# Reordering the first pair's transfers, and one routing stage, in a gated cross-attention and mixture-of-experts kernel

**Trace summary.** One profiled execution on the slowest core, in us unless ns is written; L12 is line 12 of the kernel. 1 busy time (PEld: TensorE's weight loads), 2 busy tenths in 40 slices (PEclk: granted clock), 3 DMA queues, 4 the chain that ended last, 5 costly groups with the idle time before them and its releaser, 6 DMA issues.

```text
span 1412.4 us, 44413 instructions
## 1 busy us (share of the span) xinstructions
PE 1262.8 (89%) x17040; PEld 954.2 (68%) x17040; DVE 978.8 (69%) x2468; ACT 653.6 (46%) x1652; POOL 763.4 (54%) x637
## 2 busy tenths in 40 slices
PE   7689979998998999799899989988997999999991
PEld 6467758876865877576678767765876666666660
DVE  5367846887678688757886786787776466666661
ACT  4345523544344345334443543444343357777670
POOL 3444534654456565255565545555334347878773
PEclk9989999999999999999999999999999999999995
DMA  6372541110101211010111101112000659999984
GB/s 211 108 211 93 164 80 37 30 35 22 33 22 37 56 34 34 20 39 22 28 53 47 33 22 39 27 26 61 20 26 19 160 126 222 228 224 222 211 189 91
DMA packets 124796, 118.70 MB, mean 84 GB/s; under 512 B 37576, under 2 KB 114604, under 8 KB 124604
## 3 DMA queue, kind: packets, MB, share of 16 engines
q1 hardware_dynamic: 108027, 98.54, 25.7%
q0 software_dynamic: 15696, 16.74, 7.0%
q10 hardware_dynamic: 880, 0.82, 0.2%
HBM read 83.35 MB, written 32.66 MB: 82 GB/s over the span
## 4 chain that ended last, share of the span: by engine, by line
PE 39%; DVE 26%; issue 11%; DMA 8%; SPq 6%; ACT 4%; POOL 4%; DVEq 1%; POOLq 0%; ACTq 0%
PE ps L1245 24%; PE ps L1343 11%; DVE ps L1024 6%; DMA moe_sum<-eo,xe 4%; DVE pt L1083 3%; ACT probs L785 3%; POOL pt_lo L623 2%; DVE neg_max L1039 2%; PE ps L1504 2%; DVE ps L1066 2%; DVE ut_lo L1075 2%; DVE row_inv L1055 2%; SPq L462 1%; DMA wd<-in_ed_t 1%; DMA raw<-in_ctx_rows 1%
## 5 line engine op out<-in xcount | busy, mean ns | idle before, releaser
L623 POOL TENSOR_TENSOR pt_lo<-pt,pt_hi 128x1536 bf16<-128x1536 f32 (+1 forms) x104 | 311.4, 2994 | 340.9 <-ACT pt_hi L765 336.8
L1245 PE MATMUL ps<-pt_hi,c_hi 128*128 128x256 f16 (+1 forms) x1152 | 323.1, 280 | 41.2 <-DVE ut_lo L1075 41.1
L1245 PE MATMUL ps<-pt_hi,c_lo 128*128 128x256 f16 (+1 forms) x1152 | 322.5, 280 | 0.0
L1245 PE MATMUL ps<-pt_lo,c_hi 128*128 128x256 bf16 (+1 forms) x1152 | 322.4, 280 | 0.0
L785 ACT ACTIVATE probs<-ps,neg_max 128x361 f32<-128x361 f32 x400 | 219.5, 562 | 221.9 <-DVE neg_max L1039 221.9
L1343 PE MATMUL ps<-ct_hi,q_hi 128*32 128x361 f16 x3200 | 265.1, 321 | 22.6 <-ACT probs L785 18.7
L1083 DVE STREAM_TRANSPOSE pt<-probs 128x1536 f32<-128x1536 f32 (+1 forms) x104 | 176.8, 1700 | 139.4 <-POOL pt_lo L623 87.1
L1343 PE MATMUL ps<-ct_lo,q_hi 128*32 128x361 bf16 x3200 | 264.1, 319 | 0.0
L1343 PE MATMUL ps<-ct_hi,q_lo 128*32 128x361 f16 x3200 | 263.9, 319 | 0.0
L765 ACT ACTIVATE pt_hi<-pt 128x1536 f16<-128x1536 f32 (+1 forms) x104 | 148.8, 1430 | 194.8 <-DVE pt L1083 194.8
L708 POOL DMA_INDIRECT moe_sum<-eo,xe x128 | 196.5, 1535 | 63.5 <-issue 36.8
(11 more groups left out here) (173 smaller groups left out, 2495.4 us busy)
## 6 DMA issues: line engine op xcount, KB each, us to landing
wgu<-in_egu_t SPq DMA_DIRECT2D x64, 352.0 KB
xn_rows<-row SPq DMA_DIRECT2D x15, 802.5 KB
raw<-in_ctx_rows SPq DMA_DIRECT2D x376, 32.0 KB, 1.7
raw<-in_ctx_cols SPq DMA_DIRECT2D x64, 180.5 KB, 2.3
xe<-xn_rows SPq DMA_DIRECT2D x64, 150.6 KB
wd<-in_ed_t SPq DMA_DIRECT2D x64, 88.0 KB
wd<-in_ed_t SPq DMA_DIRECT2D x64, 64.0 KB
n_hi<-in_wv_t SPq DMA_DIRECT2D x2, 1024.0 KB, 6.3
```

What stands on the lines that cost most here:

```text
L623: nc.gpsimd.tensor_tensor(pt_lo[g % 2][:, :, off:off + m], pt[:, :, 0:m], pt_hi[g % 2][:, :, off:off + m], ALU.subtract).then_inc(s_plo, 1)
L1245: ins = nc.tensor.matmul(dst, l, r, start=first and n == 0, stop=last and n == len(steps) - 1)
```

**Old kernel.**

| what | value |
|---|---|
| median of 3 runs | 1415.03 us |
| the profiled execution | 1414.01 us |
| its span | 1412.4 us |
| TensorE (PE) busy | 1262.8 us, 89% |
| VectorE (DVE) busy | 978.8 us, 69% |
| GpSimd (POOL) busy | 763.4 us, 54% |
| ScalarE (ACT) busy | 653.6 us, 46% |
| read from and written to HBM | 83.35 MB, 32.66 MB |

**Reference program.**

```python
# attention: 16 heads of 128
q = (layernorm(x) @ Wq).reshape(b, sq, H, HD) * HD ** -0.5
k = (ctx @ Wk).reshape(b, skv, H, HD)
v = (ctx @ Wv).reshape(b, skv, H, HD)
attn = softmax(einsum('bqhd,bkhd->bhqk', q, k))
x = x + tanh(g_xattn) * (einsum('bhqk,bkhd->bqhd', attn, v).reshape(b, sq, H * HD) @ Wo)
# experts: slots in token order, at most C = 150 for one expert
h = layernorm(x).reshape(-1, D)
topk_w, topk_idx = top_k(softmax(h @ gate_w.T), 6)          # then divided by their sum
pos = arange(A) - offsets[se]                               # place among the expert's tokens
buf = zeros((E, C, D)).at[se, pos_c].add(where(valid, h[st], 0))
eo = einsum('ecf,edf->ecd', silu(buf @ w_gate) * (buf @ w_up), w_down)
y = zeros_like(h).at[st].add(eo[se, pos_c] * sw * valid) + shared_swiglu(h)
x = x + tanh(g_ffn) * y
```

**Modification.**

- In the first context's load, the first halves of Wv and Wo are issued behind the row pieces, not between them, and the first two pieces of the second context ahead of them.
- The clearing of the table of rows takes the token marks of empty slots along: they are written into the source row by GpSimd, one row of a half expert for each of 75 partitions. The five transfers of marks, and the wait for all clearing ahead of them, go. There are 16 parts for rows and 4 for sums, one after each of the first four pieces and two after later ones.
- The second context's pieces are split in steps 3 to 15 of the first pair (`FIRST_PIECE_AT`), before in steps 1 to 14.
- In the drain, routing stage 10 (positions) of the pair's first batch is done by VectorE in step 25, ahead of `turn_over`, and no longer in step 26.

```diff
--- before.py
+++ after.py
@@ -63,8 +63,7 @@
 SHARED_UP = (5, 6, 4)
 SHARED_DOWN = (7, 2)
 DUMP = E * CAP
-SUMP = 95
-assert (NTOK + CAP) % SUMP == 0 and DUMP == 128 * SP_
+SUMR = -(-(NTOK + CAP) // 256) * 256
 RW = D + 1 + E
 UN = 8
 
@@ -214,10 +213,14 @@
     return sum(PIECE_LOADS[k % 2:k + 1:2])
 
 
-ROW_PARTS, MARK_PARTS = 15, PIECES - 15
-assert SP_ % ROW_PARTS == 0 and CAP % MARK_PARTS == 0
+ROW_PARTS, SUM_PARTS = 8, 2
+ZEROS = SC * ROW_PARTS + 2 * SUM_PARTS
+ZERO_AT = {k: [k] if k < 4 else [2 * k - 4, 2 * k - 3] for k in range(ZEROS // 2 + 2)}
+assert E % ROW_PARTS == 0 and SUMR % (128 * SUM_PARTS) == 0 and sum(map(len, ZERO_AT.values())) == ZEROS
 PIECE_AT = {0: {}, 1: {}}
+FIRST_PIECE_AT = {}
 for _k in range(PIECES):
+    FIRST_PIECE_AT.setdefault(3 + _k if _k < CT_PIECES else 10 + (_k - CT_PIECES) // 2, []).append(_k)
     PIECE_AT[0].setdefault(15 + _k // 2, []).append(_k)
     PIECE_AT[1].setdefault(1 + _k if _k < CT_PIECES else 9 + (_k - CT_PIECES) // 2, []).append(_k)
 SCALE_AT = {at + 1: j for j, at in ROUTE_AT.items()}
@@ -230,7 +233,7 @@
 
     xn_rows = nc.dram_tensor("xn_rows", [DUMP + NTOK * TOPK, RW], F32, kind="Internal").ap()
 
-    moe_sum = [nc.dram_tensor(f"moe_sum{n}", [NTOK + CAP, D], F32, kind="Internal").ap() for n in range(2)]
+    moe_sum = [nc.dram_tensor(f"moe_sum{n}", [SUMR, D], F32, kind="Internal").ap() for n in range(2)]
     x1_rows = nc.dram_tensor("x1_rows", [B, S, D], F32, kind="Internal").ap()
     xnt_cols = nc.dram_tensor("xnt_cols", [128, DC, NTOK], F32, kind="Internal").ap()
 
@@ -278,7 +281,6 @@
         KS = 4
         hotpos = sb(stack, "hotpos", [128, KS, E])
         row_t = hotpos[:].rearrange("p k e -> p (k e)")[:, 0:DC * S].rearrange("p (c t) -> p c t", c=DC)
-        empty = hotpos[:].rearrange("p k e -> p (k e)").bitcast(U32)[0:E, 0:CAP]
         mask = sb(stack, "mask", [128, E], BF16)
         seen = sb(stack, "seen", [128, E], BF16)
         ones = sb(stack, "ones", [128, S], BF16)
@@ -383,7 +385,7 @@
         s_split, s_chi = sem("s_split"), sem("s_chi")
         s_pads, s_seen = sem("s_pads"), sem("s_seen")
 
-        s_z, s_zero, s_mark = sem("s_z"), sem("s_zero"), sem("s_mark")
+        s_z, s_zero = sem("s_z"), sem("s_zero")
         s_xin = [sem("s_xin0"), sem("s_xin1")]
         s_res, s_gw, s_fw, s_xnt = sem("s_res"), sem("s_gw"), sem("s_fw"), sem("s_xnt")
 
@@ -470,10 +472,10 @@
             context(0, range(2, CT_PIECES))
             half = H // 2
             rows8 = lambda w, n: w[n * half * HD:(n + 1) * half * HD, :].rearrange("(h p) d -> p h d", p=HD)
+            context(0, range(CT_PIECES, PIECES))
+            context(1, range(2))
             sp.dma_start(wv_raw[:, 0:half], rows8(wv_t, 0)).then_inc(s_wn, 16)
-            context(0, range(CT_PIECES, CT_PIECES + KC // 2))
             sp.dma_start(wo_raw[:, 0:half], rows8(wo, 0)).then_inc(s_wn, 16)
-            context(0, range(CT_PIECES + KC // 2, PIECES))
             sp.wait_ge(s_wused, 2)
             sp.dma_start(wv_raw[:, half:H], rows8(wv_t, 1)).then_inc(s_wn, 16)
             sp.dma_start(wo_raw[:, half:H], rows8(wo, 1)).then_inc(s_wn, 16)
@@ -483,27 +485,23 @@
 
             def zero_part(k):
 
-                if k < ROW_PARTS:
-                    part = slice(k * SP_ // ROW_PARTS, (k + 1) * SP_ // ROW_PARTS)
-                    sp.dma_start(xn_rows[0:DUMP].rearrange("(p r) d -> p r d", p=128)[:, part],
-                                 row[:, 0:1].to_broadcast([128, SP_ // ROW_PARTS, RW])).then_inc(s_zero, 16)
+                n, k = divmod(k, SC)
+                if n < ROW_PARTS:
+                    experts = slice(n * E // ROW_PARTS, (n + 1) * E // ROW_PARTS)
+                    sp.dma_start(xn_rows[0:DUMP].rearrange("(e h q) d -> h q e d", h=SC, q=SP_)[k, :, experts],
+                                 row[0:SP_, k:k + 1].to_broadcast([SP_, E // ROW_PARTS, RW])).then_inc(s_zero, 16)
                 else:
-                    part = slice((k - ROW_PARTS) * CAP // MARK_PARTS, (k - ROW_PARTS + 1) * CAP // MARK_PARTS)
-                    sp.dma_start(xn_rows[0:DUMP, D:D + 1].rearrange("(p r) d -> p (r d)", p=E)[:, part], empty[:, part].bitcast(F32),
-                                 allow_slow_non_contiguous=True).then_inc(s_mark, 16)
-
-            def zero_sums(n):
-                sp.dma_start(moe_sum[n].rearrange("(p r) d -> p r d", p=SUMP),
-                             row[0:SUMP, 0:1, 0:D].to_broadcast([SUMP, (NTOK + CAP) // SUMP, D])).then_inc(s_zero, 16)
+                    n -= ROW_PARTS
+                    part = slice(n * SUMR // 128 // SUM_PARTS, (n + 1) * SUMR // 128 // SUM_PARTS)
+                    sp.dma_start(moe_sum[k].rearrange("(p r) d -> p r d", p=128)[:, part],
+                                 row[:, 0:1, 0:D].to_broadcast([128, SUMR // 128 // SUM_PARTS, D])).then_inc(s_zero, 16)
 
             sp.wait_ge(s_z, 2)
             for k in range(PIECES):
-                context(1, [k])
-                if k == ROW_PARTS:
-                    sp.wait_ge(s_zero, 16 * ROW_PARTS)
-                    for n in range(2):
-                        zero_sums(n)
-                zero_part(k)
+                if k >= 2:
+                    context(1, [k])
+                for part in ZERO_AT.get(k, []):
+                    zero_part(part)
             with sp.Fori(1, PAIRS) as i:
                 for j in range(2):
                     context(2 * i + j)
@@ -583,8 +581,9 @@
             chain(nc.gpsimd.memset(ident[:], 0.0))
             nc.gpsimd.affine_select(out=ident[:], in_=ident[:], compare_op=ALU.not_equal, fill=1.0, base=0,
                                     pattern=[[-1, 128]], channel_multiplier=1).then_inc(s_ident, 1)
-            nc.gpsimd.memset(row[:, 0], 0.0).then_inc(s_z, 1)
-            nc.gpsimd.iota(empty, [[1, CAP]], base=NTOK, channel_multiplier=0).then_inc(s_z, 1)
+            chain(nc.gpsimd.memset(row[:], 0.0))
+            for h in range(SC):
+                nc.gpsimd.iota(row[:].bitcast(U32)[:, h, D:D + 1], [[1, 1]], base=NTOK + h * SP_, channel_multiplier=1).then_inc(s_z, 1)
             chain(nc.gpsimd.memset(c_hi[:, :, KC - 1, :], 0.0))
             chain(nc.gpsimd.memset(c_lo[:, :, KC - 1, :], 0.0))
 
@@ -678,7 +677,7 @@
                     for at, a in events_at(s, first):
                         if a in DISPATCH_AT and not (s >= STEPS and DISPATCH_AT[a] == 1):
                             dispatch(2 * (i + at) + DISPATCH_AT[a], DISPATCH_AT[a])
-                    for k in PIECE_AT[1].get(s, []):
+                    for k in (FIRST_PIECE_AT if first else PIECE_AT[1]).get(s, []):
                         split(2 * i + 1, 1, k, not first)
                     for k in [] if last else PIECE_AT[0].get(s, []):
                         split(2 * i + 2, 0, k, True)
@@ -956,8 +955,7 @@
                 if stage_no == 0:
 
                     if isinstance(b, int) and b == 0:
-                        dve.wait_ge(s_zero, 16 * (ROW_PARTS + 2))
-                        dve.wait_ge(s_mark, 16 * MARK_PARTS)
+                        dve.wait_ge(s_zero, 16 * ZEROS)
                         dve.wait_ge(s_const, 7)
                     after(s_yfree, b + 2)
                     link(nc.vector.bn_stats(stats[0:S, 0], x1_pair[0:S, j]))
@@ -1109,11 +1107,13 @@
                             scaled(i + at, *PV[a][0:2])
                     for at, a in events_at(s, first):
                         for j, stage_no in routing_at(a, s >= STEPS):
-                            if stage_no > 0:
+                            if stage_no > 0 and not (s >= STEPS and stage_no == 10):
                                 route(2 * (i + at) + j, stage_no, j)
                     for at, a in events_at(s, first):
                         if a in SUM_AT:
                             sums(i + at, *SUM_AT[a])
+                    if last and s == STEPS - 1:
+                        route(2 * i, 10, 0)
                     if s < STEPS:
                         turn_over(i, s)
                     for at, a in events_at(s, first):
```

**Forecast.** TensorE was taken to set the pace outside its waits, so time won in them is won in the whole. Terms of 5.5, 11 and 5 us sum to 21.5, giving 1393.5 us from 1415.03, range 1384 to 1406.

**Effect.** Change in run time: -1.1%.

The kernel after takes 1398.46 us, the median of 5 runs (1394.90 to 1405.16), against 1414.25 us of the kernel before measured beside it: a ratio of 0.9890, with a 95% interval of 0.9869 to 0.9911. That is about 16 us less. The profiled execution is the fastest of the five, 1394.90 us, and its span is 19.1 us shorter than the one of before (1393.3 instead of 1412.4 us), some 3 us more than the medians differ.

The account below looks back on a forecast made before the run.

Parts of the forecast that it names:

- second term: First pair: with marks inside the clearing rows and clearing issued early, nearly all of TensorE's 8.7 us wait and 2.9 us slower clock go; 11 us.
- first term: First context's load: with context issued ahead of weights, two late pieces come sooner and TensorE's 12.9 us wait shrinks; 5.5 us.
- third term: Last pair: position stage read one step earlier, so TensorE's early heads no longer wait 5.8 us for it; 5 us.
- way to a slower kernel: Clearing transfers from 75 partitions and four weight transfers crowd, holding up context pieces or first weight products; 1425 us, slower 0.04.

**Why the prediction was nearly right in time, and only in part about the cause.**

The forecast was 1393.5 us, 1384 to 1406; 1398.46 was measured. Direction and range held. The sum of 21.5 us was too large: the two traces show 16.6 us for its three terms, 3.1 for the first context's load, 9.9 for the clearing in the first pair, and 3.7 in the drain. Marks of time are the starts of `pt_lo`, which GpSimd computes once a step, 104 times in all.

**The main cause, which the prediction did not see.** The larger part of the gain in the first pair comes from the number of partitions from which the two tables of sums are cleared. The forecast laid the 16.46 us wait of GpSimd on all that stood in SyncE's queue: fifteen clearing parts, the wait for them, the sums and five mark transfers. The sums are on that list, but their shape is not, and the gain was expected from moving the marks and issuing the clearing early. This step failed. With only the marks moved into the clearing rows, the kernel took 1414.05 us (0.998 of before, interval reaching 1.0008) and TensorE still waited 7.3 us. With only the sums cleared from 128 partitions instead of 95, and marks and wait kept, it took 1405.67 us (0.9905 of before), and TensorE's wait fell from 8.7 to 0.2 us. With sums from 95 partitions in the kernel after, TensorE waited 6.7 us there, for 2.4 in the kernel after. From the 11th to the 21st `pt_lo` the shape alone wins 11.1 us, the rest of the change without the shape 4.4, and both together 9.9. The trace has the reason: transfers from 95 partitions ran at 120 GB/s and a DMA share of 0.34, those from 128 at 340 GB/s and a share just over 1. The two rates stand to each other nearly as the two shares do, so the DMA engines moved data about as fast while they were busy, but were busy for a third of the time on average. The new clearing also changed this shape, in one line of an assertion and one of a view, and the forecast read past it. What misleads is where the time shows in the queue: the first mark transfer takes 8.15 us to issue, but that time belongs to the sums ahead of it.

The Trainium skill, page "DMA: Bandwidth & Descriptors", section "Why a DMA increments its semaphore by 16 and not by 1", states that a transfer is spread over the largest number of engines, at most 16, that divides the slowest dimension of both its sides. By that rule 95 partitions (5 times 19) get 5 engines and 128 get 16; the share of 0.31 that follows is an estimate by that page, and the trace's 0.34 agrees.

**The size of the second term.** 11 us were counted, 9.9 came. TensorE's 8.7 us and the slower clock behind them (0.91 in 32 us) did go. That the number came out so near is in good part luck: without the shape, which the forecast did not reckon with, 4.4 us came. A part of the gain is lost again, as the new order makes a wait of its own. The 12th `pt_lo`, 3.1 us ahead until then, starts at the same time as before, since GpSimd waits 3.09 and 4.41 us for row pieces. SyncE's queue took 6.32 us to issue one of these pieces, right behind two clearing parts, where such a piece also takes 1.7:

```profile
156.17 0.97 SPq L491 DMA_DIRECT2D xn_rows<-row  x2
157.26 6.32 SPq L464 DMA_DIRECT2D raw<-in_ctx_rows  x4
```

The size of this loss is not settled. With the position stage put back, which changes nothing before the last pair, the 12th `pt_lo` came 2.4 us earlier than in the kernel after, and the stretch from the 11th to the 21st took 101.38 us, where the kernel after took 103.23. The kernel with the new clearing spread one part to a piece and the old splitting steps took 102.06, between the two. So it is not shown that the pairs of clearing parts or the later splitting steps cost anything.

**The first term.** 5.5 us were counted, 3.1 came, and stayed: with the weights put back between the pieces, the first `pt_lo` came 3.4 us later, the 12th and the 21st 3.2. The step that failed is that two late pieces are two delays to be taken off. Their waits did shrink (the first piece from 3.94 to 2.52 us, the seventh from 4.29 to 1.88), but other pieces then waited longer, as the second with 1.25 us and the eighth with 0.73, which had waited for nothing: over the twelve row pieces GpSimd's waits (the idle times in brackets in its timelines, added up) come to 17.4 us, for 19.8 before. SyncE's queue spends 30.09 us on issuing the 48 loads of these pieces (31.82 before), nearly all of the time that they take; this suggests that the transfers of weights were the smaller part of the delay.

**The third term.** 5 us were counted and 3.7 came, as the wait did not go whole: TensorE's wait for the positions fell by 3.8 us, from 5.8 to 2.0. From the last `pt_lo` to the positions of the last batch the three traces with the stage early (the kernel after, and the kernel after with the weights or with the sums' shape put back) take 34.6 us, and the five with it late 37.7 to 38.3, so 3.1 to 3.7 us are won. Behind the heads the last batch's routing has a second limit, GpSimd, which dispatches the batch before it and splits the shared weights and tokens in that time: in the kernel after TensorE waits 2.1 us for it, in the two other traces 0.4. The forecast did not look past TensorE's next wait. Nor was the last turn delayed by 4 us: from the last but one `pt_lo` to the last it is 5.40 us, for 5.23 before. In the kernel before VectorE stood idle for 2.84 us ahead of that turn, waiting for GpSimd, and the position stage now fills this time:

```profile
1079.25 0.98 DVE L1083 STREAM_TRANSPOSE pt<-probs 128x768 f32<-128x768 f32 x1 [2.84 <-POOL pt_lo L623]
```

**The way to a slower kernel** was seen in 75 partitions and crowding. The crowding came, in the small (the new wait); clearing from 75 partitions did no harm that a run shows: the kernel before with the marks alone moved into its clearing rows, which clears so, took 0.998 of the time of before.

**What to carry to other kernels.**

A long issue in a queue is a symptom: look at the DMA share and the GB/s of the same stretch before blaming the transfer that is being issued. A share far under 1 while the queue is full points to the shape of the transfer ahead of it; here padding two tables from 950 to 1024 rows, so that they are written from 128 partitions, won 11.1 us in the first pair by itself, and moving and removing transfers without it 4.4. And follow a gain to the wait behind it on every engine: of TensorE's 5.8 us of wait in the drain 2.0 stayed, and GpSimd was nearly as late behind it. A single trace of each kernel was not enough for differences of 2 us: the same code took 101.4 and 103.2 us over the same ten steps.

**What was unexpected of the hardware.**

Transfers of sums from 95 partitions ran at 116 to 130 GB/s with a DMA share of 0.34 to 0.37, and those from 128 partitions at 339 to 345 GB/s with a share just over 1, in otherwise equal kernels. SyncE's next issue stood for 8 us while the slow ones ran, whatever it was: marks of 7.5 KB (8.15 us) or a clearing part of 752 KB (8.13 us).
